# Causal mask in a fused attention: from a GpSimd product after the exp to a TensorE product into the scores

### What is the reference?

```python
h = rmsnorm(x, ln1_w)
q = (h @ Wq + bq).reshape(batch, seq, NQ, HD)
k = (h @ Wk + bk).reshape(batch, seq, NKV, HD)
v = (h @ Wv + bv).reshape(batch, seq, NKV, HD)
q = rmsnorm(apply_rope(q, cos, sin), qn_w)
k = rmsnorm(apply_rope(k, cos, sin), kn_w)
k = jnp.repeat(k, rep, axis=2)
v = jnp.repeat(v, rep, axis=2)
scores = jnp.einsum('bthd,bshd->bhts', q, k) / np.sqrt(HD)
causal = jnp.tril(jnp.ones((seq, seq), dtype=bool))
scores = jnp.where(causal[None, None], scores, -jnp.inf)
attn = jax.nn.softmax(scores, axis=-1)
out = jnp.einsum('bhts,bshd->bthd', attn, v)
gate = jax.nn.sigmoid(out @ Wg + bg)
out = (out * gate).reshape(batch, seq, DIM)
x = x + out @ Wo + bo
...
```

### Which lines change?

The identity (bf16, `idb`) times a bf16 block `CAUS1` is accumulated onto the first 128 columns of the scores of each masked unit, one product for each of the four banks. `CAUS1` is 0 where the key may be seen and -1e30 where not; VectorE makes it once from `caus`. GpSimd's products behind the exps and their semaphore are gone, and the value products wait for the exps alone. GpSimd keeps the addition of `bob`.

```diff
-        WR = view(oA + 1920, 2, 8)
+        WR, CAUS1 = view(oA + 1920, 2, 8), view(oA + 1936, 64).bitcast(BF16)
...
                 for r in range(2):
                     m = mm(e, psum[:, bk + r, 0:n], KT[0:96, 2 * h + r, 1024 * b + 128 * kt:1024 * b + 128 * kt + 128],
-                           QT[0:96, 4 * (2 * h + r) + j, 1024 * b + q0:1024 * b + q0 + n], True, True)
+                           QT[0:96, 4 * (2 * h + r) + j, 1024 * b + q0:1024 * b + q0 + n], True, kt < 4 * qc)
+                for r in range(2 if kt >= 4 * qc else 0):
+                    m = mm(e, psum[:, bk + r, 0:128], idb, CAUS1, False, True)
                 m.then_inc(s_as, 1)
...
             e.wait_ge(s_ae, 2 * u + 2)
-            if kt >= 4 * qc:
-                e.wait_ge(s_ac, 2 * MASKED[u] + 2)
...
             e.tensor_scalar(NBG, sml("bgc"), 0.5, None, ALU.mult)
+            e.tensor_scalar(CAUS1, cst("caus"), 1.0, -NEG, ALU.subtract, ALU.mult)
...
             for u, (b, j, qc, kt) in enumerate(UNITS):
-                if kt >= 4 * qc:
-                    for h in range(2):
-                        e.wait_ge(s_ae, 2 * u + h + 1)
-                        e.tensor_tensor(PT[:, u % 3, 2 * h:2 * h + 2, 0:128], PT[:, u % 3, 2 * h:2 * h + 2, 0:128],
-                                        bc(cst("caus"), 1, 2), ALU.mult).then_inc(s_ac, 1)
                 if u % 6 == 3:
                     e.wait_ge(s_tp, 32)
                     e.tensor_tensor(xn(u // 6), xn(u // 6), sml("bob"), ALU.add).then_inc(s_xb, 1)
```

More of the change, by code:

```diff
@@ L1284, in build @@
         s_tr, s_ka, s_kd = sem("qk_turned"), sem("q_kept"), sem("k_kept")
-        s_as, s_ae, s_ac, s_apv = sem("a_scores"), sem("a_exps"), sem("a_masked"), sem("a_values")
+        s_as, s_ae, s_apv = sem("a_scores"), sem("a_exps"), sem("a_values")
         s_oes, s_spr, s_nrm, s_gt = sem("o_out"), sem("sums_spread"), sem("o_divided"), sem("gate_prod")
```

### What did one profiled run look like?

One profiled execution on the slowest core, in us unless ns is written; L12 is line 12 of the kernel. 1 busy time (PEld: TensorE's weight loads), 2 busy tenths in 40 slices (PEclk: granted clock), 3 DMA queues, 4 the chain that ended last, 5 costly groups with the idle time before them and its releaser, 6 DMA issues.

```text
span 1937.3 us, 26774 instructions
## 1 busy us (share of the span) xinstructions
PE 1664.8 (86%) x9385; PEld 1116.4 (58%) x9385; DVE 1106.2 (57%) x2284; ACT 932.7 (48%) x1499; POOL 858.8 (44%) x801
## 2 busy tenths in 40 slices
PE   5954999968966899975996987999999999997988
PEld 3444999936844322254993665555555555563774
DVE  5752555576879355442445697566656666544335
ACT  2312444413358888823542664555455355431363
POOL 2152221123479455523005464466665566754206
PEclk9776999979987899987998997899999999997999
DMA  9622233030000000062113000000000000012454
GB/s 350 231 73 90 88 129 133 19 114 1 1 21 1 1 6 7 6 268 86 49 47 106 1 1 33 1 1 0 1 1 1 1 0 1 1 49 93 128 159 134
DMA packets 61883, 117.80 MB, mean 61 GB/s; under 512 B 7247, under 2 KB 50499, under 8 KB 59064
## 3 DMA queue, kind: packets, MB, share of 16 engines
q1 hardware_dynamic: 53688, 95.90, 14.1%
q0 software_dynamic: 8064, 20.19, 3.2%
HBM read 72.26 MB, written 44.89 MB: 60 GB/s over the span
## 4 chain that ended last, share of the span: by engine, by line
PE 66%; DVE 12%; POOL 8%; issue 4%; ACT 4%; DMA 4%; SPq 0%; POOLq 0%; ACTq 0%; DVEq 0%
PE psum L151 62%; POOL arena L1807 3%; DMA arena<-xb 2%; DVE arena L2343 2%; DVE rounded L2281 2%; POOL arena L850 2%; DVE arena L156 1%; POOL xb L1037 1%; ACT arena L1576 1%; DVE arena L2415 1%; POOL arena L1816 1%; PE psum L667 1%; DVE arena L172 1%; DVE arena L1932 1%; POOL arena L1823 1%
## 5 line engine op out<-in xcount | busy, mean ns | idle before, releaser
L151 PE MATMUL psum<-arena 128*128 128x128 f32 (+18 forms) x5468 | 1100.1, 429 | 117.6 <-DVE arena L1702 22.3
L151 PEld LDWEIGHTS psum<-arena 128*128 128x128 f32 (+4 forms) x5468 | 612.9, 169 | 530.0 <-issue 318.6
L151 PE MATMUL psum<-rounded 128*128 128x270 f32 (+6 forms) x2688 | 476.0, 332 | 3.9 <-DVE rounded L898 1.2
L151 PEld LDWEIGHTS psum<-rounded 128*128 128x128 f32 (+3 forms) x2688 | 376.2, 186 | 88.9 <-issue 36.7
L2443 POOL TENSOR_TENSOR arena<-arena 128x1024 f32<-128x1024 f32 (+1 forms) x111 | 263.2, 2371 | 131.6 <-ACT arena L2393 127.8
L2343 DVE TENSOR_REDUCE arena<-psum 128x1 f32<-128x512 f32 x256 | 163.4, 682 | 99.8 <-PE psum L151 98.2
L2393 ACT ACTIVATE arena<-psum 128x1024 f32<-128x1024 f32 x144 | 147.2, 1024 | 147.6 <-PE psum L151 146.9
L1576 ACT ACTIVATE arena<-psum,arena 128x1024 f32<-128x1024 f32 (+1 forms) x192 | 155.6, 912 | 20.3 <-PE psum L151 19.6
L850 POOL DMA_INDIRECT arena<-yb,arena x48 | 45.9, 957 | 212.1 <-DMA yb<-arena 198.6
L1823 POOL TENSOR_TENSOR arena<-arena 128x256 f32<-128x256 f32 x128 | 99.2, 799 | 90.0 <-ACT arena L1576 89.0
L1190 POOL DMA_INDIRECT yt<-arena x40 | 39.8, 996 | 183.5 <-DVE arena L1153 178.0
(11 more groups left out here) (266 smaller groups left out, 1903.4 us busy)
## 6 DMA issues: line engine op xcount, KB each, us to landing
arena<-in_w SPq DMA_DIRECT2D x8, 2048.0 KB, 8.6
arena<-xb SPq DMA_DIRECT2D x70, 128.0 KB, 2.3
yb<-arena SPq DMA_DIRECT2D x70, 128.0 KB, 1.7
arena<-in_w1u SPq DMA_DIRECT2D x4, 2048.0 KB, 14.0
xb<-arena SPq DMA_DIRECT2D x3, 2048.0 KB, 16.0
xb<-arena SPq DMA_DIRECT2D x2, 2064.0 KB, 32.9
arena<-xb SPq DMA_DIRECT2D x8, 516.0 KB
yt<-arena SPq DMA_DIRECT2D x2, 2048.0 KB, 15.8
```

The source lines that it names most:

```text
L151: return e.matmul(o, l, r, start=start, stop=stop, skip_group_check=True)
```

### How long did it take before?

| what | before |
|---|---|
| median of 3 runs | 1938.55 us (1929.18 to 1938.9) |
| the profiled execution's own time / its span | 1939.14 us / 1937.3 us |
| PE busy, whole span | 1664.8 us (86%) |
| ACT busy | 932.7 us (48%) |
| POOL busy | 858.8 us (44%) |
| DVE busy | 1106.2 us (57%) |
| chain of waits, by engine | PE 66%, DVE 12%, POOL 8%, issue 4%, ACT 4% |
| exps of this attention (L1576), first and last start | 638.2 and 824.2 us |
| mask products (L1823), first and last start | 639.4 and 826.4 us |
| in 640 to 826 us, busy | PE 179.21, ACT 163.34, POOL 106.95, DVE 86.95 us |
| mean granted clock, whole span | 0.92 of full speed |

### What did the forecast say?

ScalarE's exps and TensorE were taken as nearly matched, TensorE tighter in masked units. Exposed identity products +13 us less 5.5 us from GpSimd gave about +7.5 us, so 1946 us, range 1932 to 1960 us.

### Faster or slower?

The kernel now needs 0.67% more time.

| what | before | after |
|---|---|---|
| median | 1936.58 us (1929.18 to 1939.26, 10 runs) | 1949.45 us (1946.32 to 1950.52, 10 runs) |
| ratio, with its 95% interval | | 1.0067 (1.0055 to 1.008) |
| the profiled execution's own time / its span | 1939.14 / 1937.3 us | 1947.56 / 1945.7 us |
| POOL busy, whole span | 858.8 us | 761.2 us |
| first exp of the attention starts | 638.2 us | 642.3 us |

The change costs 12.9 us by the medians. The two profiled executions differ by only 8.4 us, because stretches that are the same code also vary by a few us from one execution to the next. The time from that last copy to the end of the span is 1109.1 us before and 1106.9 after, so the stretch that the change touches is read by itself.

The account below looks back on a forecast made before the run.

Parts of the forecast that it names:

- 13 us lost on TensorE: Masked units: 256 added identity products of 128 columns, 0.10 us each, up to 26 us of TensorE, estimated half exposed.
- 5.5 us gained from GpSimd: 128 mask products removed: 0.40 us of TensorE's wait each round, 3.2 us in eight, about 2.5 us at loop's end.
- TensorE is the tighter engine in masked units: After eight masked units TensorE ran 4.38 us without a gap, so its queue sets when ScalarE goes on; wait 1.37 us.
- The step that failed outright: Attention loop: GpSimd mostly off the path, holding up only 0.40 us each round and the last stretch of the loop.
- The strongest rival in the forecast: Masked units: GpSimd's lag makes the waits, products hide between exps; about 1924 us; only faster by over 0.5% given, 0.14.

### Why the time rose by more than was forecast

The main cause is the work added to TensorE, which was only partly hidden. The identity products lengthen the attention's loop by 1.19 us in each of its eight rounds (24.69 us for 23.50), and GpSimd's relief gives 1.8 us back at the loop's end. A second cause, which the forecast did not have, costs about 5 us: GpSimd's 16 additions of the bias, which had stood behind the mask products, lost what held them back and now run together with VectorE's last splits of queries and keys into bf16 parts, which the first scores need, and so delay the loop's start. Up to the loop's end the trace adds 5.2 + 6.5 = 11.7 us, of the 12.9 us between the medians; the rest is no more than the runs vary. With the additions held back alone the changed kernel took 1942.17 us, 5.1 over its before; with the additions bunched alone the kernel before took 1940.38, 3.3 over. With the additions held back and the mask left out altogether it took 1934.53, so the products cost 7.6 us from end to end.

The forecast was 13 us lost on TensorE, less 5.5 us gained from GpSimd, some 7.5 us more and 1946 us; 1949.45 was measured, inside its range, but 12.9 us more than before and not 7.5, and so slower by over 0.5%, which had a chance of 0.40 behind 0.46 for less. Point by point:

- That TensorE is the tighter engine in masked units, so that products added there show in ScalarE's waits: right. ScalarE's eight exps of the first masked units went from 5.78 to 6.46 us, and with each product made twice a round grew once more, to 26.20 us.
- The size of that, 256 products of 0.10 us with half exposed, 13 us: somewhat high, and near only because two errors met. A round's 32 products added 1.58 us to TensorE's modelled busy time (22.65 to 24.23 us), 0.05 us each and not 0.10; and 1.19 us of it showed, three quarters and not half. The rest, 0.4 us, filled time in which TensorE had stood idle: one of its two waits in each round, the 0.40 us that the next point describes, is gone after the change. How much of the 0.05 us is the product and how much its weight load, no run tells apart. Eight rounds at 1.19 us are 9.5 us, 0.037 us for each product. From the first exp to the last the trace shows 8.3 us more, as the first four units took less after (7.07 us for 7.99), with a mean granted clock of 0.73 for 0.57 of full speed over their first 8 us. The second set of products cost 0.047 us each, as less idle time was left to fill.
- The gain from GpSimd, 3.2 us from waits of 0.40 us each round and about 2.5 at the end: the first half missed. With the mask left out on both engines a round took 23.52 us, the 23.50 of before. The profile puts that wait of TensorE down to GpSimd, but in the kernel the scores that follow it wait only for an exp of ScalarE, which frees their banks; GpSimd's product, which the value products behind them need, ended at nearly the same moment. With GpSimd's products gone the wait is still 0.40 us, now put down to that exp, and ScalarE's own waits stay at 0.35 and 1.36 us. The end gained 1.8 us (4.0 to 2.2 us from the last exp's start to the last copy).
- The step that failed outright is one that the sum left out. It took GpSimd for an engine off the path, whose work only falls away. The mask products were also the pacing of the additions behind them: in program order, an addition could not run before the exps of its unit. Without them nothing but a condition long met stood before the additions, and all 16 ran from 627.25 us on, 11.28 us in all. VectorE's casts beside them went from 0.23 to 0.56 us and 0.19 to 0.73 us, its copy from 0.19 to 0.67 us. With one more wait, on the exps, the casts were back at 0.23 and 0.19 us, and the loop started 13.8 us after the start of GpSimd's last power operation ahead of it, for 18.5 after the change and 13.3 before.
- The net was forecast low because the overlooked 5 us and the 3.7 us of credit that did not come (5.5 less 1.8) outweighed the 3.5 us by which the exposed products were put too high (13 less 9.5). That the forecast was as near as it was is in part luck.

The strongest rival in the forecast, that GpSimd's lag made the long waits and the time would fall to about 1924 us, is ruled out by the kernel with no mask at all: 1934.53 us (ratio 0.9994, 0.9981 to 1.0008), with the same waits of 0.35 and 1.36 us for TensorE.

On the second cost the Trainium skill, "SBUF — State Buffer", section "Who interferes with whom", says that VectorE shares a port pair with GpSimd as an exclusive lock, taken by a VectorE instruction with two SBUF inputs beside a GpSimd one that reads SBUF, and by copies and casts in their two-port modes, and that the one who comes second waits for the whole of the other's instruction. Beside the additions this case's trace agrees: nearly every VectorE operation there is drawn out to 0.51 to 0.99 us, about the 0.7 us of one addition, two-input ones and casts alike. Beside a power operation of GpSimd (128x20, 3.5 us) it does not: while that ran, a cast of VectorE took 0.23 us and a two-input operation on 128x256 took 0.42, as they did with GpSimd idle. So waiting for the whole of the other's instruction is not what every pair does here; the measurement decides.

On the first the Trainium skill, "TensorE: Matmul & The Clock Gate", section "Back-to-back issue gap", has about 81 ns for a product of 128 columns with its weight load in a sustained stream, and 56 ns alone. By that the 256 products would be an estimated 14 to 21 us of TensorE's time. No run here shows their cost alone. In the loop they add 1.58 and then 1.62 us a round to TensorE's modelled busy time, 49 and 51 ns each and 12.6 us in all for the first set, somewhat below that estimate, and 37 and 47 ns of it show on the path.

### What carries over to other kernels?

Before work is taken off an engine, look at what follows it in that engine's program order: the work removed may be the only thing that holds the next work back, and that work then runs as soon as its own waits allow, beside whatever is on the path at that time. Give what stays a wait of its own at the place where it used to run. And a short wait of the tighter engine for the one relieved is not a gain by itself: the profile names the condition that came last, and another may end at almost the same time. Read in the kernel what the waiting instruction waits for, and see when each condition ended; the loop with the work left out altogether tells the same in one run.

### What did the runs show of the hardware?

- GpSimd additions of 128x256 f32, 0.7 us each, slow most VectorE operations beside them by two to four times, though those are small: a cast of 128x64 took 0.73 us for 0.19. GpSimd's power on 128x20 (3.5 us each) did not do that: casts and copies of VectorE that ran while one was under way kept 0.19 to 0.23 us, and a two-input operation on 128x256 its 0.42 us.
- GpSimd's mask products had slowed VectorE in the loop as well: the gating operation on 128x512 with two SBUF inputs took 1204 ns on average beside them and 688 ns without them. It was not on the path, and that gain of 0.5 us each changed nothing in the round.
- Two sets of 32 short bf16 products in a round of 24 us cost 1.18 and then 1.50 us, at a granted clock of 1.00 in both; TensorE's modelled busy time grew by about 0.05 us for each product.
